# Routing and placing a mixture of experts by chunks of 512 tokens instead of halves of 1024, in one block with attention

### What does this kernel compute?

```
scores_for_choice = sigmoid(x @ gate_w.T) + gate_bias
group_scores = sum of the two best of each group of 8 experts     # 8 groups
masked = scores_for_choice where the group is among the 4 best, else 0
topk_idx = the 8 best experts of masked;  topk_w = their scores, normalised, * 2.5
routed = sum over the 8 of topk_w * (silu(x @ gw.T) * (x @ uw.T)) @ dw.T
shared = the same mlp, with an inner width of 176, for every token
out = routed + shared
```

### What does the change do?

- The `experts` block is gone: its work is appended to each engine's list in the attention block (`tiles_sync`, `tiles_gpsimd`, `tiles_scalar`, `tiles_vector`, `tiles_tensor`). Its buffers lie over attention's (slot_x over kbd, back over vbd, and so on), which the traces' names show.
- Slots are given by chunk: an even chunk takes whole pages from the half's start; the odd chunk first fills the rows that are left in these pages, and jumps to fresh pages behind them (`edge`, `jump`). Scatters go chunk by chunk, `groups_due` has a row for each chunk, and gathers go chunk by chunk. One `directory()` serves both halves.
- Chunk 0 is routed and placed in the last stage. `sign_values(3)`, and with it the transfers of chunk 3's values, moves out of that stage to behind `places(1)`.
- The shared expert runs behind the tiles, chunk 3 first; weight loads follow other steps of attention.
- `groups()` finds the two best of each group by a tree of two-operand max and min over all 32 groups at once.

The core of the diff:

```
-def scatter(g, h, slots_d, rows8, xn2, slots_filled):
-    for i in range(h * HT, (h + 1) * HT):
+def scatter(g, m, slots_d, rows8, xn2, slots_filled):
+    for i in range(m * S, (m + 1) * S):
...
+        PAIRS = S * 8
+        ADD_FROM = (GROUPS - 6, GROUPS + 2, 2 * GROUPS - 6, LAST + 2)
+        ADD_LAG = GROUPS - 5
+        SHARED = (3, 0, 1, 2)
+        LAST_FREE = NCHUNK * PAIRS - PAIRS // 2
+        def backward(m):
+            q, k, i = m // PAIRS, 7 - m % PAIRS // S, m % S
+            return q, q * S + i, k
...
+        def tiles_gpsimd(pool):
+            pool.wait_ge(due_ready, 1)
+            pool.wait_ge(r_ps, 2 * NCHUNK)
+            for m in range(NCHUNK * PAIRS):
+                q, n, k = backward(m)
...
+                if m % S == 0:
+                    pool.wait_ge(groups_stored, awaited[k])
+                if m >= BACK:
+                    pool.wait_ge(added, m - BACK + 1)
...
+        def tiles_vector(dve):
...
+                while m < 7 * (s - ADD_LAG) // 3 and s >= ADD_FROM[m // PAIRS]:
+                    add_back(m)
+                    m += 1
+            for n in range(2 * NCHUNK):
+                shared_hidden(n)
+                if n % 2 and n > 1:
+                    shared_add(n // 2 - 1, m)
+                until = LAST_FREE - 2 * (2 - n) if n < 3 else LAST_FREE + 2 * (n - 2)
+                while m < until:
+                    add_back(m)
+                    m += 1
...
             measured(NCHUNK - 2)
+            values_out(NCHUNK - 1)
             values_in(NCHUNK - 1)
-            for n in range(4):
-                sp.wait_ge(sh_hid_ready, n + 1)
...
+            sp.wait_ge(mb_ready, NCHUNK)
+            for a in range(D_EARLY, NE, D_STEP):
+                down_weights(a, a + D_STEP)
+            for n, (step, count) in enumerate(((dm_ready, NCHUNK), (rz_ready, NCHUNK), (pr_ready, NCHUNK * 4),
+                                               (lg_ready, NCHUNK - 1), (amp_ready, NCHUNK * 4 - 2),
+                                               (amp_ready, NCHUNK * 4))):
+                sp.wait_ge(step, count)
+                up_weights(n)
             measured(NCHUNK - 1)
...
-                for s in range(S):
-                    for g in range(NG):
-                        ins = v.max(top[:, s, g, :], choice[:, s, g, :])
+                c.step(v.tensor_tensor(hi, all8[:, :, 0:4], all8[:, :, 4:8], ALU.max))
+                c.link(v.tensor_tensor(lo, all8[:, :, 0:4], all8[:, :, 4:8], ALU.min))
+                c.step(v.tensor_tensor(mid, hi[:, :, 0:2], hi[:, :, 2:4], ALU.min))
...
+            def slots(m):
+                dve.wait_ge(place_ps, m + 1)
...
+                if old:
+                    c.link(v.tensor_tensor(fresh[:, :], pages[:, 1, :], pages[:, 0, :], ALU.subtract))
...
+                    c.link(v.tensor_tensor(over[:, :, :], over[:, :, :],
+                                           jump[:, :].unsqueeze(1).to_broadcast([P, S, NE]), ALU.mult))
+                    c.link(v.tensor_tensor(here, here, over[:, :, :], ALU.add))
...
             def stages(f, b=None, w=None):
+                if w == 1:
+                    groups()
+                    experts_picked(0)
...
+                if w == 1:
+                    slots(0)
                 entangle(f, 1)
+                if w == 1:
+                    rows_of_slots(0)
...
-            places(0)
+            places(1)
+            owners(0)
+            sign_values(NCHUNK - 1)
             pattern_square(NCHUNK - 1)
```

More of the change, by code:

```diff
@@ L414, in stages @@
             def stages(f=None, b=None, w=None):
-                if f is not None:
+                if f is not None and f + 1 < NCHUNK:
                     values_out(f)
@@ L549, in _ @@
                 stages(f=j + 2, b=j + 1, w=j)
-            slots_out(0)
+            for m in range(NCHUNK):
+                slots_out(m)
+            tiles_gpsimd(pool)
         @block.vector
@@ L789, in places, with rows_of_slots @@
+            def rows_of_slots(m):
+                old, tiles = m % 2, slice(m * S, (m + 1) * S)
+                carry()
+                for i in range(m * S, (m + 1) * S):
                     k = c.step(v.max(pos8[:, i, :], pos[:, i, :]))
@@ new lines, in places, with owners @@
+            def places(m):
+                slots(m)
+                rows_of_slots(m)
+            def owners(h):
+                c.link(v.tensor_scalar(taken_by[:, :], ends[:, :, :].rearrange("p o e -> p (o e)"), tile_n[:, 0:1], None,
+                                       ALU.is_le))
+                c.link(v.tensor_reduce(tile_e[:, h, 0:1], taken_by[:, :], AX.X, ALU.add))
+                c.link(v.tensor_scalar(tile_e[:, h, 1:2], tile_e[:, h, 0:1], NE - 0.5, -float(NE), ALU.is_ge, ALU.mult))
+                c.link(v.tensor_tensor(tile_e[:, h, 0:1], tile_e[:, h, 0:1], tile_e[:, h, 1:2], ALU.add))
+                v.tensor_scalar(tile_e[:, h, 2:3], tile_e[:, h, 0:1], float(NE - 1), float(NI), ALU.min, ALU.mult)\
@@ L920, in stages @@
                     normalise(f + 1, mv, rt, std, rstd, std1, xn, xn_ready)
-                sign_values(f)
-                if w is not None and w > 0:
-                    groups()
+                    sign_values(f)
                 pattern_square(b)
@@ L993, in _ @@
             logits(NCHUNK - 2)
[L994 to L995 removed]
             scores(NCHUNK - 2)
[L997 to L1003 removed]
+            for k in range(4):
+                amplitudes(NCHUNK - 1, k)
             groups()
[L1005 removed]
             experts_picked(NCHUNK - 2)
+            places(2)
             residual(NCHUNK - 1)
@@ L1011, in _ @@
             scores(NCHUNK - 1)
-            shared_hidden(6)
-            shared_add(2)
             groups()
-            shared_hidden(7)
             experts_picked(NCHUNK - 1)
-            shared_add(3)
-            places(1)
-            last_places(1)
-            groups_awaited(1)
+            places(3)
+            owners(1)
+            directory()
+            tiles_vector(dve)
         @block.scalar
@@ L1421, in stages @@
                     max_back(b)
+                if w == 1:
+                    places(0)
                 entangle(f, 1)
@@ L1740, in _layouts @@
+            places(3)
+            directory()
+            tiles_tensor(pe)
 def _layouts(np_, i):
```

868 lines of the change are left out of this document (427 added, 441 removed).

### What does the profiler show before the change?

The page is one execution under the profiler, slowest core; times in us unless marked ns, Lnnn a source line. Parts: engine busy times, 40 slices in busy tenths (PEclk is TensorE's granted clock), DMA queues, the critical chain, the costliest instruction groups (busy, mean ns, idle before and its releaser), DMA issues. The chain is left out here.

```text
span 575.1 us, 11608 instructions
## 1 busy us (share of the span) xinstructions
PE 428.4 (74%) x3624; PEld 348.3 (61%) x3625; DVE 371.5 (65%) x1311; ACT 264.5 (46%) x465; POOL 283.8 (49%) x342
## 2 busy tenths in 40 slices
PE   2493798899879969589464199999999999992000
PEld 1241755674675468256333199999999999992000
DVE  5888246887788976458876039996466666565222
ACT  5653276269356730435130056666666666651000
POOL 8230040023000000477777377777777777777774
PEclk9788579779957985689775589999999999997555
DMA  7298477557912580586551267767777777745122
GB/s 180 65 356 195 62 283 253 88 224 245 202 28 58 85 154 21 78 235 206 158 159 50 85 220 227 235 226 226 227 223 228 236 232 220 233 147 160 50 55 73
DMA packets 107999, 96.20 MB, mean 167 GB/s; under 512 B 34482, under 2 KB 82866, under 8 KB 107954
## 3 DMA queue, kind: packets, MB, share of 16 engines
q1 hardware_dynamic: 95154, 62.09, 40.9%
q0 software_dynamic: 12800, 33.57, 17.7%
HBM read 44.25 MB, written 51.38 MB: 166 GB/s over the span
## 5 line engine op out<-in xcount | busy, mean ns | idle before, releaser
L97 POOL DMA_INDIRECT slot_rows<-xn,rows x128 | 124.9, 976 | 145.7 <-DVE rows L797 98.5
L1571 POOL DMA_INDIRECT back<-slot_rows,rows x128 | 123.1, 962 | 39.0 <-issue 32.3
L1689 PE MATMUL bank<-wall,slot_xT 128*128 x512 | 88.2, 316 | 0.0
L1689 PEld LDWEIGHTS bank<-wall,slot_xT 128*128 128x128 f32 x512 | 77.7, 193 | 0.0
L1617 DVE TENSOR_TENSOR hid<-gate,bank 128x176 f32<-128x176 f32 x128 | 41.6, 336 | 43.9 <-ACT gate L1590 43.0
L1709 PE MATMUL bank<-wall,hidT 88*128 x512 | 67.8, 275 | 1.4 <-DVE slot_y L1624 1.4
L1582 ACT ACTIVATE slot_xT<-bank 128x512 f32<-128x512 f32 x64 | 38.2, 597 | 60.7 <-PE bank L1680 60.7
L507 POOL DMA_DIRECT2D slot_rows<-pos x32 | 17.3, 546 | 98.2 <-ACT wall L1048 76.2
L1624 DVE COPY slot_y<-bank 128x512 f32<-128x512 f32 x64 | 44.3, 692 | 32.8 <-PE bank L1709 30.8
L1264 PE MATMUL bank<-qs,kbd 128*32 128x16 f32 x1024 | 47.7, 250 | 22.6 <-DMA kbd<-k_strips 22.6
L1709 PEld LDWEIGHTS bank<-wall,hidT 88*128 88x128 f32 x512 | 62.2, 192 | 1.9 <-issue 1.9
(11 more groups left out here) (240 smaller groups left out, 687.2 us busy)
## 6 DMA issues: line engine op xcount, KB each, us to landing
slot_rows<-pos POOLq DMA_DIRECT2D x32, 512.0 KB, 5.4
slot_x<-slot_rows SPq DMA_DIRECT2D x64, 256.0 KB
slot_rows<-slot_y SPq DMA_DIRECT2D x64, 256.0 KB
wall<-in_wpack SPq DMA_DIRECT2D x22, 256.0 KB
q_strips<-wall SPq DMA_DIRECT2D x16, 256.0 KB, 3.2
qs<-q_strips SPq DMA_DIRECT2D x16, 256.0 KB, 5.4
k_strips<-wall SPq DMA_DIRECT2D x8, 256.0 KB, 3.9
kbd<-k_strips SPq DMA_DIRECT2D x16, 128.0 KB, 6.7
```

What stands on the lines that cost most here:

```text
L97: g.indirect_dma_start(out=slots_d[h][:, :], out_offset=at_k, in_=xn2[:, i, :], in_offset=None)\
L1571: nc.gpsimd.indirect_dma_start(out=back[:, m % BACK, :], out_offset=None, in_=slots_d[h][:, :], in_offset=at_k).then_inc(back_in[m % BACK ...
L1689: ins = t.matmul(bank[2 + 2 * (r4 % 2) + n // 2][:, n % 2 * 2 * NI:(n % 2 + 1) * 2 * NI], slot_xT[:, r4 % 2, n * P:(n + 1) * P], up_cols[: ...
```

### What were the times without the change?

| | |
|---|---|
| median of 3 runs | 576.73 us (576.47 to 576.83) |
| the profiled execution | 576.84 us |
| its span, first to last instruction | 575.1 us |
| mean granted TensorE clock | 0.826 of full speed |
| TensorE busy | 428.4 us (74%) |
| DVE busy | 371.5 us (65%) |
| GpSimd busy | 283.8 us (49%) |
| ScalarE busy | 264.5 us (46%) |
| last attention matmul, first slot transpose | 314.67 us, 328.53 us |
| last gather issued | 568.69 us |

### Faster or slower?

Faster: a run takes 4.2% less time than it did.

The changed kernel takes 552.25 us (median; 551.69 to 552.91) beside 576.60 us for the kernel before: a ratio of 0.958, 95% interval 0.956 to 0.960. The forecast was 551.0, in a range of 540 to 563. The profiled execution has a span of 551.2 us, 1.7 more than the sum in the prediction.

What follows compares the result with a forecast made beforehand. GpSimd's queue was taken as the bound, stored groups just behind. First slot transpose 314.7 + 153.1 to store 48 + 0.6 + 74.7 of gathers + 6.4 tail = 549.5 us span, so 551 us; range 540 to 563.

Steps and rivals of the forecast that it cites:

- What bounds the kernel: Before the change: GpSimd's unbroken queue of scatters and gathers, with SyncE's counted stores only 4.3 us behind as second limit.
- T0 = 314.7: Start of TensorE's first slot transpose, against 328.53 before: -13.8 us, all put down to the block boundary; bounds 309 and 328.
- nothing hangs on it: Said of GpSimd's scatter 0, estimated to start near 193 us from DVE's order in the stage.
- The boundary case (565): Rival: the 13.7 us are the first tiles' own start, first slot transpose stays at 328.5, time 565; chance 0.05.
- The due counts: Stored groups that gathers wait for: chunk 2 needs 43, then 46, up to 51; chunk 3 53 to 58.
- the slower case: Rival: chunk 2's slots spread to group 58, its first gather waits for store 60, time 592; chance 0.03.
- GpSimd 13 us off the path: At chunk 2's gathers: GpSimd alone would be there at 455, store 48 comes at 467.8, so scatters are off the path.
- Stage, groups, places: DVE's routing steps: stage w = 1 ends at 211.3, groups and experts_picked(1) at 221.9; tree -0.3 us a chunk.
- Chunk 3's values: Late values let weigh(3) start at 253.5; it takes 8 us, bounds 5 and 10 by TensorE's clock.
- Strips behind the weights: Rival: chunk 3's output strips queue behind 17 weight loads, residual(3) at 292 instead of 280, time 559; chance 0.15.
- Shared expert: 8 x 2.7 us on TensorE beside the last 28 gathers, from 509: costs nothing; without cover 22 us at the end.
- The term of 74.7 us: GpSimd's gathers behind store 48: 59 x 1.266 us, after 0.6 us from store to gather.

Runs made afterwards that it cites:

- before_count_sooner: Kernel before the change, with a group counted as stored behind the next group's store instead of the third next: 576.54 us, ratio 0.999.
- count_sooner: Changed kernel with a group counted as stored behind the next group's store instead of the third next: 547.29 us, against 552.25.
- dues_of_half: Changed kernel with each chunk's gathers waiting for the group counts of its half's second chunk: 587.57 us, ratio to the kernel before 1.019.
- groups_max8: Changed kernel with the 32 maxima of a row in place of the tree for the group scores: 552.55 us, against 552.25.
- scatter0_13later: Changed kernel with GpSimd's first scatter also waiting for chunk 1's logits, 13.7 us later: 551.14 us, against 552.25.
- two_blocks_with1: Changed kernel with the block boundary back and chunk 0's scatters waiting for chunk 1's rows; first block ends with chunk 1's scatters: 573.65 us.
- two_blocks: Changed kernel with the block boundary back; scatters of chunks 0, 1 and half of chunk 2 in the first block: 557.29 us, against 552.25.
- two_blocks_32: Changed kernel with the block boundary back and all 32 scatters of chunk 2 in the first block instead of 16: 571.48 us.

### Why was the prediction right, and where it was not?

- **What bounds the kernel.** Right. Before, GpSimd's queue (before_count_sooner, no gain); after, stored groups, at counts 43 and 46 (count_sooner).
- **T0 = 314.7, "all of it the block boundary".** The size was right (314.07), and the step that failed is its cause. "The end of one block and the start of the next, and the first loads" cost 3.65 us by themselves. The other 10 of the 13.7 were GpSimd's drain behind half 0's late scatters. Those scatters held the tiles by themselves, too: without the barrier but with the late scatters T0 was 319.90. The prediction took the earlier trace rows's idle time as the price of a boundary and didn't ask who came to it last, though the 8.81 us of the earlier trace rows stood beside it. So "nothing hangs on it", said of scatter 0's start, holds for the 13 us of slack only: 37.8 us later, T0 and GpSimd's queue both move. T0 came out right because both causes, the drain and the late scatters, went with the change; the sum had neither.
- **The rivals.** The boundary case (565) rightly doubted that a boundary as such costs 13.7 us, but its own cause, the first tiles' start, and the gap that was to stay did not show. The due counts held, and dues_of_half shows that the slower case was real: with them by half the kernel loses 1.9%.
- **GpSimd 13 us off the path.** Right: its waits before gathers 64 and 68 were 13.5 us; 13.7 us later cost nothing, 37.8 cost 13.6.
- **Stage, groups, places.** Stage end 212.4 (211.3), `places(1)` at 221.9 (221.9), `sign_values(3)` done at 238.7 (237.4), last amplitude 264.1 (264.4), `residual(3)` 280.7 (281.0), from there to the last transpose 33.3 (33.7; its terms add up to 33.6). The tree gave its 0.3.
- **Chunk 3's values.** The time came out (weighing at 254.5, 253.5 forecast) for a wrong reason. The transfers were quicker than priced (v_rows to the first load 2.4 us, not 5.6), and what held the weighing were the logits ahead of it in TensorE's list. It took 6.7 us, between the bounds of 5 and 10, and that was luck. The granted clock during it was 0.62 here and in groups_max8 (6.68 us), and 1.00 (2.4 GHz) in the ten other profiles with the changed lists, where it took 4.38, below the lower bound; so the whole tail does not run at 1.2 GHz. From 282 to 314 the granted clock was 0.50 (1.2 GHz), as from 300 to 315 in the earlier trace rows. The weighing in scatter0_13later:

```profile
252.50 4.38 PE L1663 MATMUL bank<-vbd,ex 64*32 64x128 f32 x128 [0.50 <-issue]
```

- **Strips behind the weights.** In the profile of the changed kernel they did not reach DVE: `residual(3)` starts with no idle time ahead of it. But yin arrived only with TensorE waiting for it, 2.70 us, and the output ended 0.5 us before DVE needed it. In five of the eleven other profiles with the changed lists DVE did wait for that output, 0.39 to 1.77 us, so this rival stood within 2 us of the path. TensorE's output and DVE's residual in the changed kernel, then in scatter0_13later:

```profile
277.99 2.23 PE L1679 MATMUL bank<-wout,yin 128*128 128x128 f32 x8 [2.70 <-DMA yin<-y_rows]
280.68 0.69 DVE L1021 TENSOR_TENSOR x<-x,bank 128x512 f32<-128x512 f32 x1
```

```profile
277.32 2.24 PE L1681 MATMUL bank<-wout,yin 128*128 128x128 f32 x8 [4.85 <-DMA yin<-y_rows]
279.65 0.69 DVE L1023 TENSOR_TENSOR x<-x,bank 128x512 f32<-128x512 f32 x1 [1.77 <-PE bank L1681]
```

- **Shared expert.** Hidden, as forecast.
- **Gathers.** The term of 74.7 us was 77.3: the one gather held behind 12 adds, which no row foretold. The 0.6 us from store to gather come from no row either; they were 1.1.

### What carries over to other kernels?

Before an idle stretch at a barrier is called the barrier's price, look up each engine's arrival: here the last to come was GpSimd, whose drain ended 8 to 9 us after its last transfer. Work on a queue engine that is free to run later should stand behind a barrier, or the barrier should go. When the bound is a count that another engine signals, counting sooner gains time without any faster work (5.0 us between the medians here), and an engine whose list holds waits for late data (DVE's adds here) should have the data's due times in its order.

### What did the runs show that was not expected?

- GpSimd's drain at the end of a block ended 8.0 us (before, before_count_sooner, two_blocks_with1), 9.2 (two_blocks) and 9.3 us (two_blocks_32) after its last indirect transfer's record.
- One gather of 0.95 us took 2.58 to 4.50 us when it met 12 to 16 of DVE's adds without a gap; waits between the adds (4.28 us for 16 adds without them, 6.54 for 17 with them) took that away.
- The same attention code brought the first slot transpose at 311.5 to 314.3 us in different executions. The spread is there early: in the same executions DVE's `residual(2)` started at 241.4 to 244.3 us. Its cause is open.
